# Value rounds of the wide blocks one at a time, and two semaphores for the exponentials

### Which function is being tuned?

```python
q = (x @ Wq.T).reshape(d, n, h)      # d = 128 heads, n = 2708, h = 8
k = (x @ Wk.T).reshape(d, n, h)
v = (x @ Wv.T).reshape(d, n, h)
a = jnp.einsum('dnh,dmh->dnm', q, k) * scale
a = a + spatial_encoding + edge_encoding     # both are adj
a = jax.nn.softmax(a, axis=2)
out = jnp.einsum('dnm,dmh->dnh', a, v)
out = out.reshape(n, h * d)
return out @ Wo.T
```

### Which lines change?

TensorE: in the wide blocks the rounds 4 and 5 of the head before go behind units 0 and 1 (both went behind unit 1), and rounds 0 to 3 of the head itself behind units 3, 5, 7 and 9 (they went in twos behind 5 and 9). The narrow blocks keep their places. ScalarE: in the wide blocks the sums are copied out after unit 0's exponential and the seed of unit 2, where it was after unit 2's exponential and ahead of the seed of unit 4. The drains ahead of the seeds become waits for the exponential just issued. The semaphore that counts the exponentials is split into one for the even and one for the odd heads.

```diff
-        logits, exp_done, pv_rounds = sem("logits"), sem("exp_done"), sem("pv_rounds")
+        logits, pv_rounds = sem("logits"), sem("pv_rounds")
+        exp_done = [sem(f"exp_done{j}") for j in range(2)]
...
+        def old_rounds(s, u):
+
+            if s.kind is MAIN:
+                return range(ROUNDS - 2 + u, ROUNDS - 1 + u) if u < 2 else ()
+            return range(ROUNDS - 2, ROUNDS) if u == 1 else ()
+
+        def rounds_at(s, u):
+
+            if s.kind is MAIN:
+                return range((u - 3) // 2, (u - 1) // 2) if u >= 3 and u % 2 else ()
+            return range((u - 5) // 2, (u - 1) // 2) if u in (5, 9) else ()
...
-            pe.sem_inc(exp_done, 3 + 2 * UNITS)
+            pe.sem_inc(exp_done[1], UNITS)
...
-                done_before = 2 * UNITS if turn == 0 and u <= 5 else 0
-                pe.wait_ge(exp_done, done_before + UNITS * turn + u + 2)
-                if turn == 0 and u == 5:
-                    pe.sem_inc(exp_done, -2 * UNITS)
+                if u == 1:
+                    pe.wait_ge(exp_done[1 - s.j], UNITS)
+                else:
+                    pe.wait_ge(exp_done[s.j], u - 1)
+                if u == 5:
+                    pe.sem_inc(exp_done[1 - s.j], -UNITS)
...
-                        if u == 1 and before:
-                            values(before, ROUNDS - 2)
-                            values(before, ROUNDS - 1)
-                        if u == 5:
+                        if before:
+                            for rnd in old_rounds(s, u):
+                                values(before, rnd)
+                        if rounds_at(s, u) and 0 in rounds_at(s, u):
                             pe.wait_ge(v_padded, turn + 1)
-                        if u in (5, 9):
-                            values(s, (u - 5) // 2)
-                            values(s, (u - 5) // 2 + 1)
+                        for rnd in rounds_at(s, u):
+                            values(s, rnd)
...
-                            .then_inc(exp_done, 1)
-                        if u == 2 and before:
+                            .then_inc(exp_done[s.j], 1)
+                        if u in (0, 2, 4, 6, 8):
+                            act.wait_ge(exp_done[s.j], u + 1)
+                            seed(s, u + 2)
+                        if u == (0 if s.kind is MAIN else 2) and before:
                             act.wait_ge(pv_rounds, ROUNDS * turn + ROUNDS)
                             keep_sums(before)
-                        if u in (0, 2, 4, 6, 8):
-                            act.drain()
-                            seed(s, u + 2)
                         if u == UNITS - 2 and n1 and not (turn == 1 and after):
-                            act.drain()
+                            act.wait_ge(exp_done[s.j], u + 1)
                             seed(n1, 0)
```

More of the change, by code:

```diff
@@ L838, in last_values @@
             def last_values(s):
-                pe.wait_ge(exp_done, 2 * UNITS + 3)
+                pe.wait_ge(exp_done[s.j], UNITS)
                 values(s, ROUNDS - 2)
```

### What does the profiler show before the change?

The page is one execution under the profiler, slowest core; times in us unless marked ns, Lnnn a source line. Parts: engine busy times, 40 slices in busy tenths (PEclk is TensorE's granted clock), DMA queues, the critical chain, the costliest instruction groups (busy, mean ns, idle before and its releaser), DMA issues. The chain is left out here.

```text
span 15413.3 us, 293461 instructions
## 1 busy us (share of the span) xinstructions
PE 13569.8 (88%) x87962; PEld 5979.6 (39%) x87962; DVE 12601.9 (82%) x39829; ACT 12254.8 (80%) x14309; POOL 948.3 (6%) x4629
## 2 busy tenths in 40 slices
PE   5779999998999998999999899999989999899987
PEld 3323333333333333333333333333334444444445
DVE  3778888887888887888888788888878888788875
ACT  1468888887888887888888788888878888788871
POOL 0000000000000000000000000000000000000000
PEclk8989999999999999999999999999999999999997
DMA  6352222332222222222222222222233333333335
GB/s 235 114 132 59 59 59 59 59 61 79 54 54 55 57 55 78 55 55 56 54 54 54 80 55 55 55 57 54 54 78 74 73 74 74 83 74 74 73 95 173
DMA packets 1347748, 1137.93 MB, mean 74 GB/s; under 512 B 875197, under 2 KB 1180245, under 8 KB 1336806
## 3 DMA queue, kind: packets, MB, share of 16 engines
q1 hardware_dynamic: 1347638, 1136.60, 29.0%
HBM read 1011.68 MB, written 135.90 MB: 74 GB/s over the span
## 5 line engine op out<-in xcount | busy, mean ns | idle before, releaser
L1230 DVE CUSTOM_DVE_ANT_0 arena<-psP,arena 128x452 f32<-128x452 f32 (+3 forms) x16896 | 9872.5, 621 | 2190.2 <-PE psP L753 2077.1
L979 ACT ACTIVATE arena<-psS 128x1024 f32<-128x1024 f32 (+1 forms) x8448 | 7487.0, 915 | 1699.2 <-PE psS L758 1215.8
L758 PE MATMUL psS<-arena 75*128 75x512 bf16 (+1 forms) x16896 | 5310.7, 359 | 1164.7 <-ACT psS L957 1134.7
L753 PE MATMUL psP<-arena 72*128 72x452 bf16 (+1 forms) x16893 | 5254.3, 361 | 219.3 <-DVE part_max L1230 200.2
L957 ACT ACTIVATE psS<-arena 128x1024 f32<-128x1024 f32 (+1 forms) x4608 | 4271.0, 927 | 524.8 <-DMA arena<-adj_t 149.2
L788 PE MATMUL psO<-arena 128*32 128x512 f32 (+4 forms) x36864 | 3760.6, 526 | 0.8 <-ACT arena L979 0.8
L753 PEld LDWEIGHTS psP<-arena 72*128 72x128 bf16 (+1 forms) x16893 | 1749.1, 106 | 3289.7 <-DVE part_max L1230 2088.6
L758 PEld LDWEIGHTS psS<-arena 75*128 75x128 bf16 x16896 | 1466.3, 99 | 2929.6 <-ACT psS L957 1968.4
L1247 DVE TENSOR_TENSOR psS<-psS,arena 128x512 f32<-128x512 f32 (+1 forms) x3840 | 2424.2, 631 | 27.5 <-PE psS L758 27.0
L778 PE MATMUL psS<-ident,arena 128*128 128x128 f32 (+1 forms) x14080 | 2129.7, 269 | 0.0
L778 PEld LDWEIGHTS psS<-ident,arena 128*128 128x128 f32 (+1 forms) x14080 | 1781.3, 142 | 389.1 <-issue 6.8
(11 more groups left out here) (113 smaller groups left out, 2791.6 us busy)
## 6 DMA issues: line engine op xcount, KB each, us to landing
arena<-k_parts SPq DMA_DIRECT2D x1536, 380.8 KB
arena<-in_adj SPq DMA_DIRECT2D x30, 2708.0 KB, 12.5
arena<-q_parts SPq DMA_DIRECT2D x3072, 24.0 KB
arena<-v_tiles SPq DMA_DIRECT2D x768, 88.0 KB, 3.0
arena<-in_adj SPq DMA_DIRECT2D x39, 1354.0 KB, 8.7
arena<-att_out SPq DMA_DIRECT2D x84, 576.0 KB, 7.3
att_out<-arena SPq DMA_DIRECT2D x2048, 18.0 KB
arena<-q_parts SPq DMA_DIRECT2D x1536, 15.5 KB
```

The source lines that it names most:

```text
L753: pe.matmul(psP[0:r, c % 3, 0:w], q_max[s.j][0:KQ, t * P:t * P + r], k_max[s.j][0:KQ, cc * CW:cc * CW + w], start=True, stop=True).then_in ...
L758: return pe.matmul(psS[:, pair(s.j, u) + x, 0:kind.w].rearrange("p (t n) -> p t n", t=kind.nt), k_exp[s.j][0:KQ + 3, c * P:(c + 1) * P], q ...
L979: act.activation(probs[:, u, :, 0:w], psS[:, slot:slot + 2, 0:w], ACT.Exp, scale=2.0)\
L1230: dve.tensor_tensor_reduce(junk[0:r, c % 3, 0:w], psP[0:r, c % 3, 0:w], adj_rows[0:r, t, cc * CW:cc * CW + w], 1.0, LOWEST, ALU.add, ALU.m ...
```

### How long did it take before?

| | |
|---|---|
| time, median of 3 | 15417.28 us (15413.88 to 15428.3) |
| the profiled execution | 15415.11 us |
| its span | 15413.3 us |
| PE busy | 13569.8 us (88%) |
| DVE busy | 12601.9 us (82%) |
| ACT busy | 12254.8 us (80%) |
| L979, exponentials | 8448, 7487.0 us |
| L957, seeds | 4608, 4271.0 us |
| L788, value matmuls | 36864, 3760.6 us |

### What was expected?

Nothing was taken as saturated in the wide blocks; engines wait on each other. Bursts gain 1 us a head, start even, 0.35 us given back, waits equal: 0.65 us times 512 heads, 330 us, giving 15090 us, range 14820 to 15440.

### What happened to the run time?

The kernel now needs 2.2% less time.

| | before | after |
|---|---|---|
| time, median of 4 runs | 15422.79 us (15413.88 to 15429.06) | 15075.01 us (15066.75 to 15081.3) |
| ratio of after to before | | 0.9775, interval 0.9758 to 0.9792 |
| span of the profiled execution | 15413.3 us | 15065.0 us |
| ScalarE's exponentials: idle time ahead of them | 1699.2 us | 878.6 us |
| ScalarE's copies of the sums: idle time ahead | 1.3 us | 654.9 us |

The account below looks back on a forecast made before the run.

Parts of the forecast that it names:

- The largest term of its sum: Wide blocks: halving bursts of two value rounds removes ScalarE's waits of 1.22 and 1.14 us nearly whole, 1 us a head.
- two of the smaller ones: TensorE nearly full, 0.35 us a head given back; and a wait for ScalarE's own exponential equal to a drain.
- The burst of two rounds stalls both other engines, and cutting it gives about 1 us a head: Wide blocks: 16 matmuls in 1.92 us hold up scores and logits; two halves of about 0.96 us save 1 us a head.
- At the head's start the changes cancel: Exponential 1 nearly 1 us later behind round 5, but the later copy and a burst before exponential 2's logits go: about even.
- TensorE is nearly full, so part of it is given back: Wide blocks: PE is busy 18.1 of a head's 20 us, so units can't close up fully; 0.35 us a head lost.
- A wait for ScalarE's own exponential equals a drain: Ahead of ScalarE's seeds: replacing the drain, 0.08 us from the exponential's end to the seed, changes nothing.
- the prediction's rival: Early sums hold ScalarE behind round 5; own-semaphore waits cost 0.05 us more, six times a head: 15620 us, slower 0.16.
- The other side that the prediction named: Head's start: early sums put ScalarE behind round 5 in every head; with dearer waits 0.4 us net, 15620 us, slower 0.16.

### Why was the prediction right, and which of its steps were not?

The forecast was 15090 us, the kernel took 15075 us. The largest term of its sum was right; two of the smaller ones missed, one to each side, and a gain that the sum did not have filled the rest. That the time came out within 15 us is in that part luck.

The main cause of the gain is that rounds 0 to 3 of the values no longer go in twos behind units 5 and 9 but one at a time behind units 3, 5, 7 and 9, and in it the cut of the burst behind unit 5. With everything else of the change kept and only these four rounds put back in twos, the kernel takes 15561.68 us, 487 us more than the change and more than before: 283 us are heads lengthened by falls of the clock, some 200 us the other heads, 0.39 us each. With rounds 4 and 5 left together the same single edit is worth 732 us (15698.50 against 14966.06 us), 213 us of it such falls. The second cause is the waits in place of the drains: alone they gave 216 us, on top of the moved rounds 79 us. The single rounds with the copy left late were not run, so what they give without the early copy is not known from a run.

**The burst of two rounds stalls both other engines, and cutting it gives about 1 us a head: right.** While TensorE made two rounds, 1.92 us, neither scores nor logits went out, and ScalarE's exponential 6 waited 1.22 and 1.14 us in the two heads of a pair, VectorE 1.22 us. At that place ScalarE now waits 0.35 us and VectorE 0.36 us. The stretch of ScalarE that holds this wait, from the seed of unit 6 to that of unit 8, fell from 4.25 to 3.37 us: 0.88 us a head against the 1 us of the prediction. The prediction did not say which burst it was: it is the one behind unit 5, and cutting the one behind unit 9 took away no wait of ScalarE's within the head.

**At the head's start the changes cancel: right in its balance, wrong in its parts.** The prediction set the longer wait of exponential 1 against the copy that moved away and the burst cut behind unit 1. From the seed of unit 2 to that of unit 4 ScalarE took 4.47 and 4.99 us in two successive heads before (4.72 us in the mean of all) and 4.72 us after. But the early copy is a loss of 0.47 us a head by itself (19.75 to 20.22 us, all bursts kept), since ScalarE stands up to 1.90 us at round 5 with all that comes behind it in its order. The Trainium skill has ScalarE strictly first in, first out, on the page "Perfetto Trace Analysis", under "Tensor Engine Instruction (MATMUL, LD_WEIGHTS)"; the 654.9 us of new idle time ahead of the copies agree. With rounds 4 and 5 together and the copy early, taking rounds 0 to 3 singly cuts the start from 5.14 to 4.51 us, so these rounds earn at this place too. And splitting rounds 4 and 5 costs 0.22 us a head where the others are single: with the two together the kernel takes 14966.06 us, 109 us less than the change. TensorE's round 4 ahead of unit 1 delays unit 1 and with it round 5, for which the copy then waits 1.24 us instead of 0.99 to 1.08 us; that order of causes is read from the timelines and was not tested further.

**TensorE is nearly full, so part of it is given back: right, but under-sized.** Against 0.35 us forecast, 0.50 us were given back, and the trace shows where. The rounds that moved behind units 3 and 7, where none had stood, make exponentials 4 and 8 wait 0.14 and 0.24 us, and the stretches that hold them grew from 2.96 to 3.16 us and from 2.96 to 3.26 us.

Taken together, an undisturbed head lost 0.88 us behind unit 5, regained 0.50 us behind units 3 and 7, stayed even at its start and lost the remaining 0.15 us from the seed of unit 10 to the next head's seed of unit 2, where the drains went: 19.96 to 19.44 us, 0.52 us net, where 0.65 us were forecast. The same net from runs that differ in one edit each, starting at the 19.97 us of the split semaphore alone: -0.23 (waits for drains), +0.47 (early copy), -1.00 (rounds 0 to 3 single), +0.22 us (rounds 4 and 5 split). The terms do not simply add: with rounds 4 and 5 split, the four single rounds are worth 0.39 us and not 1.00 us, and the difference lies at the head's start.

**A wait for ScalarE's own exponential equals a drain: this step failed.** In the median over the wide blocks it takes 1.06 us from an exponential's start to its seed's where the drain took 1.10 us, six times a head; the prediction's rival had even priced the wait at 0.05 us more. With only the semaphores and these waits changed the kernel took 15203.68 us, 216 us less than before; with only the drains put back into the whole change it took 15153.62 us, 79 us more. The waits gain 0.23 us a head among bursts and 0.10 us without them, since ScalarE then waits for TensorE behind four of its six seeds anyway. In the narrow blocks they gain some 36 us (3598 against 3561 us), falls of the clock included, of which the prediction had nothing.

**What the prediction did not have: the falls of TensorE's clock.** In the wide blocks of before, 38 heads, in some stretches every tenth, were lengthened by 1 to 2 us each, 56 us in all, as the granted clock fell to its lower level (in one such head, 0.57 over 4 us); after, no wide head away from a change of block was so lengthened. That is some 16% of the 348 us by which the span shrank. What would have been found by asking for it: the longest wait of an exponential for logits was 2.8 us in a stretch whose usual one was 1.22 us. The range held the missed 56 us. With 22 us of the narrow blocks they made up for a head that gained 0.13 us less than forecast, 66 us over the wide blocks.

The other side that the prediction named, a start of the head that costs more than the bursts gave, exists: with the semaphores and waits changed, no round moved and the copy early, the kernel took 15698.50 us, 495 us more than with the copy late, 213 us of it falls of the clock. With rounds 0 to 3 single and the copy as early it took 14966.06 us, so that loss was met together with the bursts. What the early copy costs with these rounds single was not measured.

### What carries over to other kernels?

When three engines feed each other in program order, put long stretches of one engine's independent work in smaller pieces, and try each piece's place by itself: here four of six rounds gained and the split of the other two lost 109 us. The pieces are not free either: new waits of 0.14 and 0.24 us stand where a piece was put and none had been. A copy that waits for another engine holds all that stands behind it: here, with the bursts kept, it was 0.47 us a head cheaper where its input was already done. Before crediting an edit with a time, compare heads without a fall of the clock and count the falls apart; two kernels whose undisturbed heads agree within 0.01 us differed by 144 us, 122 us of it in the wide heads that such falls lengthened.

### What did the hardware show that was not expected?

A change of bookkeeping alone, one semaphore count split in two, left the undisturbed heads as they were (19.96 and 19.97 us) and made the kernel 144 us slower: 122 us by 105 instead of 38 lengthened wide heads, 16 us in the narrow blocks. In a fall the granted clock was 0.57 to 0.60 over 4 to 8 us, and it came after a head's start in which TensorE had waited for ScalarE: 1.07 us for the seed of unit 4 (before, and with the split alone), or 0.63 and 0.54 us within three microseconds (copy early, bursts kept; 0.20 and 0.55 us in one lengthened head). With the waits alone, the same wait was 0.88 us and no such fall came; in the whole change waits of 0.63 and 0.62 us stand about six microseconds apart and none came either. That goes together with the falls, but most heads with the longer waits had none, so it is an association and no more. Why the split alone moved the number of falls is open; no run here tells it.
